# Two attention layers with 8-wide heads, rewritten: block-diagonal keys, one score matmul per batch, block transposes on VectorE, division after the value matmuls

## The diff under test

The layers are rewritten so that the softmax stays in the layout in which the scores come out, and the heads are summed inside PE.

- **Keys** (`narrow_keys`): k goes to a DVE bank. One DVE instruction adds the bias, multiplies by a 0/1 pattern (`quarter8`) and writes four copies, 128 x 1024: copy g is zero outside the rows of group g (block-diagonal keys).
- **Values** (`narrow_spread`): v of each sequence is computed four times, into the four groups of 32 partitions: 32 matmuls with 128 x 32 weights and 128 columns, in two `aR` banks. ACT drains each bank with four scaled copies (`drain_spread`), so that partition group h keeps head h of each group. a3 also writes four 0/1 columns beside each 32 value columns, by which its row sums come out of the value matmul.
- **Scores**: one matmul of 128 rows, 128 weight columns and 128 moving columns per sequence, 8 in all, into one PSUM pair. x1 adds its mask inside PE: before each score matmul one of 32 rows with an identity, into the same columns.
- **Softmax**: maximum and subtraction read PSUM directly; exp on ACT (`narrow_exp`); then one DVE block transpose of 128 x 1024 (`narrow_transpose`) in the place of sum, reciprocal and product.
- **Values out**: x1: 4 matmuls with 256 columns give the row sums, 32 matmuls with 32 x 32 outputs the sums over keys; ACT makes the reciprocal of the sums as Ln and Exp, DVE multiplies once. a3: 32 matmuls with 36 moving columns, straight to token-major; DVE takes one reciprocal of 32 elements and two products. x1's value bias goes into its output bias once, in the setup.
- The 8 PE transposes, the ACT copies of PT, the mask products and head sums, and a3's transposes back are gone. a3o has 6 stages and not 7.

```diff
-                      x2=2 * NB + 4, a2=6, f2=2, x3=6, a3p=3, a3o=7, f3=3 + TG)
+                      x2=2 * NB + 4, a2=6, f2=2, x3=6, a3p=3, a3o=6, f3=3 + TG)
...
+                def narrow_keys(weight, rhs):
+                    mm(bank(dR, "k")[:, 0:TOK], weight, rhs, start=True, stop=True).then_inc(*dR.filled.done)
+                def narrow_spread(tokens, weight):
+                    for n in range(2):
+                        ps = bank(aR, ("v", n))
+                        for b in range(BT):
+                            for h in range(4):
+                                last = mm(ps[32 * h:32 * h + 32, 128 * b:128 * b + 128], tokens[:, BT * n + b, :], weight, start=True, stop=True)
+                        last.then_inc(*aR.filled.done)
+                def narrow_scores(ring, q, kB, mask=None):
...
+                    for n in range(2):
+                        for b in range(BT):
+                            bb, at = BT * n + b, ps[n][:, 128 * b:128 * b + 128]
+                            if mask is not None:
+                                mm(at, w("eye4_one")[0:T, :], w(mask)[0:T, :].unsqueeze(1).to_broadcast((T, 4, T)), start=True, stop=False)
+                            last = mm(at, q[:, bb, :, :], kB.rearrange("p (g b k) -> p g b k", g=4, b=NB)[:, :, bb, :],
+                                      start=(mask is None), stop=True)
```

The value matmuls of x1 on PE, with the row sums ahead of them, and those of a3:

```diff
+                    for g in range(4):
+                        mm(ps[1][32 * g:32 * g + 32, 0:TOK], w("quarter8"), ET[:, :, g, :], start=True, stop=True)
+                    for bb in range(NB):
+                        for g in range(4):
+                            at = 128 * bb + 32 * g
+                            last = mm(ps[0][32 * g:32 * g + 32, 32 * bb:32 * bb + 32], Vs[s][:, at:at + 32], ET[:, bb, g, :],
+                                      start=True, stop=True)
...
+                                last = mm(ps[t][32 * b:32 * b + 32, 36 * g:36 * g + 36], ET[:, bb, g, :], a3_V[s][:, 4 * bb + g, :],
+                                          start=True, stop=True)
```

The softmax on DVE:

```diff
+                def narrow_less_max(ring, S, odd_one):
+                    src = full_pair(ring, "s")[:, :, :].rearrange("p a (g k) -> p a g k", k=T)
...
+                    then(V.tensor_reduce(mx, src, AX_X, ALU.max))
+                    V.tensor_tensor(S.rearrange("p (a g k) -> p a g k", a=2, k=T), src, bc(mx, 3, (128, 2, 16, T)),
+                                    ALU.subtract).then_inc(*ring.drained.both())
+                def narrow_transpose(ET, S):
                     dve.wait_ge(*e_ready[s].next("DVE", trip))
-                    over_sum(T, odd_one)
+                    V.transpose(ET, S).then_inc(*p_ready[s].done)
```

More of the change, by code:

```diff
@@ L403, in project_out @@
                         if bias is not None:
-                            last = mm(ps[:, 128 * t:128 * t + 128], w("ones128")[32:33, :], row(bias), start=False, stop=True)
+                            last = mm(ps[:, 128 * t:128 * t + 128], w("eye4_one")[32:33, :], row(bias), start=False, stop=True)
                     last.then_inc(*dR.filled.done)
@@ L544, in f0 @@
                     project_out([mid[:, 768:768 + TOK]], [w("f0_WvT")])
[L547 to L564, removed]
-                        last.then_inc(*aR.filled.done)
[L566 to L569, removed]
-                        for m in range(2):
-                            b = 2 * h + m
-                            if m == 0:
-                                mm(ps[0][0:64, 0:128], Vs[s][32 * b:32 * b + 32, 0:64], PTt[0][32 * b:32 * b + 32, 0:128], start=True, stop=True)
-                            for t in range(TG):
-                                for g in range(4):
-                                    at = 128 * t + 32 * g
-                                    last = mm(ps[m][32 * g:32 * g + 32, 128 * t:128 * t + 128], Vs[s][32 * b:32 * b + 32, at:at + 32],
-                                              PTt[t][32 * b:32 * b + 32, 128 * g:128 * g + 128], start=True, stop=True)
-                        last.then_inc(*ring.filled.both())
-                    yield
-                    pe.wait_ge(*mix_ready[s].next("PE", trip))
@@ L1265, in _ @@
             dve.wait_ge(mags_summed, 1)
+            V.tensor_tensor(row("x1_bout"), row("x1_bout"), actb[1][32:33, 0:128], ALU.add)
             then(V.tensor_scalar(col("meanw", 0, 4), actb[0][:, 0:4], 1.0 / (D * D), 1e-5, ALU.mult, ALU.max))
@@ L1553, in x1p @@
+                def narrow_transpose(ET, S):
+                    dve.wait_ge(*e_ready[s].next("DVE", trip))
+                    V.transpose(ET, S).then_inc(*p_ready[s].done)
+                def x1p():
+                    narrow_keys(x1_kB, w("x1_bk"))
+                    yield
+                    narrow_less_max(oR, Sm[s], 1)
                     yield
-                    yield from narrow_softmax(oR, "x1_mask", 1)
+                    narrow_transpose(x1_ET, Sm[s])
                 def x1o():
@@ L1557, in x1o @@
                     yield
-                    own_heads(oR, x1_om)
-                    V.tensor_scalar(oT[s][:, :], oT[s][:, :], w("x1_bv"), None, ALU.add).then_inc(*mix_ready[s].done)
+                    ps = full_pair(oR, "o")
+                    dve.wait_ge(*sums_ready.next("DVE", trip))
+                    last = V.tensor_tensor(oT[s][:, :], ps[:, 0, 0:TOK], x1_inv, ALU.mult)
+                    drained(oR, last, 2)
+                    V.memset(col("spare", 5), 0.0).then_inc(*mix_ready[s].done)
```

155 lines of the change are left out of this document (84 added, 71 removed).

## The program it belongs to

```python
# x1: cross attention of layer 1 (context reduced to 31 tokens and the mean of all 257)
qry = (attend_from @ w_q + b_q).reshape(B, S, 16, 8)
key, val = jnp.split(attend_to @ w_kv + b_kv, 2, axis=-1)
logits = jnp.einsum('bshd,bzhd->bhsz', qry, key) - triu_mask * 1e12
out = jnp.einsum('bhsz,bzhd->bshd', softmax(logits), val)
return out @ w_out + b_out
...
# a3: self attention of layer 3 (8 key heads, each for two query heads; quantized weights and inputs)
sim = jnp.einsum('bghnd,bhsd->bghns', q, k) / sqrt(8)
out = jnp.einsum('bghns,bhsd->bghnd', softmax(sim), v)
out = layernorm(out, ln_g, ln_b)
return bitlinear(out, wo, bo)
```

## Where the time went without the edit

| | |
|---|---|
| time before, median of 3 runs | 7036.16 us (7031.7 to 7041.08) |
| span of the profiled execution, first to last instruction | 6974.0 us |
| median less span, taken as the time around the span | 62.2 us |
| PE busy | 5171.6 us, 74% of the span |
| DVE busy | 3139.9 us, 45% |
| ACT busy | 1901.3 us, 27% |
| POOL busy | 660.4 us, 9% |
| mean granted TensorE clock | 0.740 of full speed |

### Its profile

One profiled execution on the slowest core, in us unless ns is written; L12 is line 12 of the kernel. 1 busy time (PEld: TensorE's weight loads), 2 busy tenths in 40 slices (PEclk: granted clock), 3 DMA queues, 4 the chain that ended last, 5 costly groups with the idle time before them and its releaser, 6 DMA issues.

```text
span 6974.0 us, 94942 instructions
## 1 busy us (share of the span) xinstructions
PE 5171.6 (74%) x32012; PEld 3702.6 (53%) x32012; DVE 3139.9 (45%) x8375; ACT 1901.3 (27%) x5099; POOL 660.4 (9%) x438
## 2 busy tenths in 40 slices
PE   6868687686876868768786686866778668786777
PEld 4545555465554655545554465544655446554455
DVE  3545335453444534445344543445434454444543
ACT  3223132232322323223132231422323223232231
POOL 1101011010200102001020010200102000020000
PEclk7758687696866968668686686867868578685777
DMA  3000000001000010000100001000000000000000
GB/s 116 1 1 1 32 10 1 1 1 37 4 1 1 1 37 5 1 1 1 37 4 1 1 1 39 3 1 1 13 27 3 1 1 13 27 3 1 1 1 2
DMA packets 17466, 74.76 MB, mean 11 GB/s; under 512 B 2106, under 2 KB 10298, under 8 KB 10436
## 3 DMA queue, kind: packets, MB, share of 16 engines
q1 hardware_dynamic: 16964, 68.29, 3.0%
HBM read 66.18 MB, written 2.10 MB: 10 GB/s over the span
## 4 chain that ended last, share of the span: by engine, by line
issue 82%; POOL 9%; PE 6%; DVE 2%; ACT 1%; POOLq 0%; DVEq 0%; ACTq 0%
POOL own L1196 3%; POOL big L1196 2%; POOL odd L1213 2%; POOL mid L1196 2%; POOL own L1201 1%; PE dveb L401 1%; PE actb L863 1%; PE oddb L873 0%; PE evenb L554 0%; PE dveb L704 0%; PE evenb L685 0%; PE oddb L554 0%; PE evenb L608 0%; PE oddb L677 0%; PE evenb L654 0%
## 5 line engine op out<-in xcount | busy, mean ns | idle before, releaser
L1196 POOL TENSOR_TENSOR own<-own,rinv 128x1028 f32<-128x1028 f32 x128 | 243.4, 1901 | 3045.0 <-DVE rinv L1665 3045.0
L935 ACT ACTIVATE lnv<-mv,wts 128x2 f32<-128x2 f32 x257 | 75.9, 295 | 1487.6 <-DVE mv L1348 1445.7
L393 PE MATMUL actb<-wts,xn 128*128 128x128 f32 x418 | 118.3, 385 | 474.9 <-DVE xn L1354 228.0
L942 ACT ACTIVATE PT<-actb 128x512 f32<-128x512 f32 (+2 forms) x576 | 314.1, 578 | 455.2 <-PE actb L642 151.2
L685 PE MATMUL evenb<-ctxT,big 128*128 128x257 f32 x1024 | 286.8, 404 | 127.2 <-ACT own L1098 115.2
L1098 ACT ACTIVATE own<-evenb,nmax 128x257 f32<-128x257 f32 x512 | 239.3, 473 | 424.6 <-DVE nmax L1651 424.6
L393 PEld LDWEIGHTS actb<-wts,xn 128*128 128x128 f32 x418 | 59.3, 188 | 531.4 <-issue 478.3
L1453 DVE CUSTOM_DVE_ANT_0 big<-evenb,own 128x257 f32<-128x257 f32 x512 | 198.8, 421 | 304.3 <-issue 303.7
L704 PE MATMUL dveb<-PT,ctx 128*128 128x512 f32 x512 | 263.8, 640 | 60.2 <-ACT PT L942 60.2
L685 PEld LDWEIGHTS evenb<-ctxT,big 128*128 128x128 f32 x1024 | 180.3, 196 | 234.8 <-ACT own L1098 166.5
L436 PE MATMUL evenb<-big 32*128 32x257 f32 x1024 | 237.4, 500 | 59.1 <-DVE nmax L1453 43.3
(11 more groups left out here) (350 smaller groups left out, 11639.1 us busy)
## 6 DMA issues: line engine op xcount, KB each, us to landing
ctxT<-in_ctxT SPq DMA_DIRECT2D x16, 1032.0 KB, 4.6
own<-in_fside SPq DMA_DIRECT2D x64, 257.0 KB, 7.8
ctx<-in_ctx SPq DMA_DIRECT2D x16, 1024.0 KB, 6.8
wts<-in_weights SPq DMA_DIRECT2D x1, 10592.0 KB
big<-in_fold SPq DMA_DIRECT2D x1, 2048.0 KB, 8.6
x<-in_x SPq DMA_DIRECT2D x16, 128.0 KB, 2.4
out<-xn SPq DMA_DIRECT2D x16, 128.0 KB, 1.9
mid<-in_ints SPq DMA_DIRECT2D x1, 576.0 KB
```

Source lines behind the costliest of these rows:

```text
L393: last = transpose(ps[:, 128 * t:128 * t + 128], xn[s][:, t, :], ident)
L942: op = activation(dst, ps[0:parts, 0:n], func or ACT.Copy, scale=scale)
L1196: nc.gpsimd.tensor_tensor(P[:, :, 0:SK], P[:, :, 0:SK], rinv[0][:, :].unsqueeze(2).to_broadcast((128, 4, SK)), ALU.mult).then_inc(*p_ready ...
```

## A guess before measuring

No engine is full; engines wait for each other in turn, in four rounds. 9 + 2.9 + 13 + 19.5 + 6.5 = 50.9 us a trip, 407 us over 8 trips, gave 6629 us; range 6460 to 6775 us.

## Timing with the edit

Run time went down by 7.5%.

| | before | after |
|---|---|---|
| median of 4 runs each, same chip | 7033.93 us (7029.5 to 7041.08) | 6504.11 us (6501.57 to 6507.93) |
| ratio | | 0.9251, 95% interval 0.9233 to 0.927 |
| span of the profiled execution | 6974.0 us | 6504.3 us, its own time 6506.1 us |
| mean granted clock | 0.740 | 0.765 |

What follows compares the result with a forecast made beforehand.

Steps and rivals of the forecast that it cites:

- the first case: Whole kernel: shorter chains in four rounds at a mixed clock, 407 us gained, 6629 us; chance 74%.
- A: Round of stream 0's layer x1: shorter chain from k projection to output projection, 9 us a trip gained.
- B: Round of stream 0's layer a1, narrow layer woven in: faster scores and a freed wait, 2.9 us a trip gained.
- C: Round of stream 0's layer a3: a3's chain shorter and x3's scores earlier, 13 us a trip gained.
- D: Round of stream 0's layer f3: 19.5 us a trip gained before its long block, 6.5 at its end by earlier quantization.
- Spread: 32 PE matmuls spreading v over four column groups: 2.1 us at 2.4 GHz, 4.2 us at 1.2 GHz.
- Values: 32 PE matmuls for values out: 1.0 to 4.2 us, taken as 2.6; x1's sums add 0.9 at 1.2 GHz.
- Transpose: DVE block transpose of 128 x 1024: a plain pass of 1.25 us; rival of 6.55 us gave 6799 us, chance 8%.
- 62.2 us around the span: Time outside the profiled execution's span, added to 6567 us to reach 6629 us.
- rival 1: Denser PE work keeps the clock up: toward 6439 us, some 6490 with only A's and B's scores slow; chance 12%.
- Column groups: Rival for PE's spread and value matmuls: groups don't overlap, 787 us lost in 32 calls, 7416 us; chance 3%.
- the other stream: Rival: f0, a1, x3 and f3 hold each round's end, so nothing is gained, 7036 us; chance 3%.

## Afterwards

### Why the prediction was right, and where it was off

The forecast was the first case, shorter chains at a mixed clock, and the parts bear it out in kind. In size the sum was short, where the clock stood higher than it took it and where it priced terms too high. 407 us were summed. The four rounds gave 512, so 105 more; other rounds gave back 42; and the two profiled executions stood 60 us closer together than the medians, mostly because that of before was a short one. That makes 530.

- **A**, 9 forecast, 9.6 measured. The scores came out at 9.1 us, the mean of both clocks that was taken; sums and values at 1.9 us for 3.5; f0's two projections stand in front of them for 1 us, which the sum left out. So 9.6 beside 9 is in part errors that cancel.
- **B**, 2.9 forecast, 8.1 measured: the one term that was badly off. The scores gave 3.8 of 3.7, and from their end to L649 (L642 before) another 2.8 were saved: 2.2 of the 2.4 in the freed wait, 0.6 because a1's product came that much sooner. But the spread was booked as 3.2 us lost and cost 0.7, since it ran in 3.0 us and the kernel before had waits of its own in the same place; and a1's projections behind it ran at the high clock, L615 in 1.99 us instead of 3.62, with the next one 2.8 instead of 4.9. The first was a term mis-sized, the second one left out.
- **C**, 13 forecast, 17.2 measured. The sum took nearly the low-clock end (12.3, against 19). The scores took 1.95 us, the price at the high clock, and the spread 2.5, near it. The round's mean clock, 0.58 for 0.56, doesn't show that: the granted clock was at its high level from 3153.5 to 3160.3 alone, over spread and scores and the start of the wait behind them, and the values and x3's scores ran at the low one.
- **D**, 19.5 and 6.5 forecast, 21.6 and 7.5 measured in the trip shown, the first for the same reason as C. The late quantization was the right cause of the second. Its removal did one thing more, putting the gate matmuls ahead of the values, 3.0 us by the seventh stage put back; the prediction had that order in its first part without saying that the stage sets it.
- **Spread**: 2.1 and 4.2 us at the two clocks were the bounds, 2.5 to 3.6 the four rows. **Values**: 1.1 to 1.2 us, at the lower end of 1.0 to 4.2. **Transpose**: 1.25, on the path in A and C only. **Division**: 1.7 us in A for 1.4.
- **62.2 us around the span** was a wrong reading. Nothing lies there; the profiled execution was a short one. As the gain was taken off the median, the forecast didn't suffer. But its 14 us, 0.2%, for telling two kernels apart were too few: one program ranged over 66 us.
- **Side sums.** Three don't come out of the prediction's own terms, none of them is in the forecast, and the range moves by some 2 us: B all at the high clock is 7.0 us and not 7.4, all rounds at the low one 42.0 and not 41.7, and rival 1 with the two scores left at 11.6 us is 6519 and not 6490.
- **The rivals.** Column groups do overlap (32 spread matmuls in 2.5 to 3.6 us), the transpose is plain, and the other stream doesn't set the rounds. A to D gained 64.0 us a trip, two thirds of the way from 41.7 all low to 74.6 all high: part of that is the clock of rival 1 (B's projections, C's and D's scores), part are terms priced too high (values, spread). In the x0 round the clock then went the wrong way, which no case held. That a shorter D moves x0 into another stretch of the clock is a guess: the seventh stage made D longer and x0 5.3 us shorter, but the doubled transpose made x0 4.8 us shorter with D as it was.

What sets where the clock falls in x0, a0, x2 and f2 stays open: the runs show that these rounds move by up to 5 us with edits elsewhere, and x0 by 4 us from trip to trip with none, not by which rule.

### What to carry to other kernels

Price a rewrite round by round along the chain that ends last: the rounds of the two halves, each made alone, added up to those of the whole (65.2 and 65.3 us a trip), while totals hid 15 us or added 40. On an engine whose clock moves, an edit of a few us must be read in its own round's rows, over several executions of both kernels. Matmuls of different row counts belong in blocks, not in turns; and where PE waits at the start of every round, idle work ahead of the wait can be worth more than the next rewrite (182 us here, where x1's rewrite gave 144).

### What was not expected of the hardware

The clock can fall while PE is busy without a break (A, at 2720 us). One and the same program ran from 6974.9 to 7041.1 us; between its two traces, 44 us apart, f2 makes 15 us, x0 12 (103 or 107 us a trip), C 9 and x2 6. Two overwritten matmuls a round took 182 us off 6504. An alternation between 32 and 128 rows costs 0.25 us at the low clock and 0.16 at the high one, so most of it goes with the clock, but not all: half of 0.25 would be 0.125.
